# Tables of unread bf16 products at TensorE's waits in a one-core recurrent and attention network

## The edit

Two tables of digits are added, one for batches 0 to 6 and one for the last batch. `unread(name, n, b, to)` issues as many bf16 products (128 rows by 128, 256 columns) as the digit says, into half a bank that the stream owns at that point and whose content is not wanted. One or several `unread` calls stand ahead of the semaphore waits in A and in B, in every batch. The digits add up to 285 for a batch of the first table and to 422 for the last batch; the call in `probs` is left out for batch 0. The 512-column `fill` of the last batch goes away: it made 144 products. Where the buffer is guarded by another wait (that a copy has read a bank), this wait moves ahead of the `unread`, and in three places to an earlier point of TensorE's program than before: `ctxT` in A's second pass and in B's `context`, `v_copied` and `turned_k` ahead of the q and k products of a tile. The wait on `low` moves ahead of the substitution's slices. The lists of slices are untouched.

```diff
+        UNREAD = dict(xT="4", v="1026", stacked="5", probs="000002006021001002014000", ctxT="1", x1="08",
+            T_copied="0", rowsT="222", substitution="8393998", product="008",
+            state="0040224150421354", y="82", turn_q="02871012", turn_k="42942041", hT="10",
+            normed_qk="02010110", turn_probs="4203705690320054", context="0050202060100010",
+            wo="10", y_new="03", normed="03", h_ready="10", glu="10", scores="0000000000000000",
+            hidden="00", w2="00")
+        UNREAD_LAST = dict(xT="1", v="2202", stacked="2", probs="000088040001027061001030", ctxT="1",
+            x1="63", T_copied="8", rowsT="481", substitution="6161696", product="529",
+            state="0051401711152214", y="80", turn_q="46199095", turn_k="21053148", hT="59",
+            normed_qk="09350842", turn_probs="0213116000504421", context="2000002000901050",
+            wo="26", y_new="39", normed="94", h_ready="74", glu="70", scores="1417112112413010",
+            hidden="05", w2="00")
+
+        def unread(name, n, b, to, start=True):
+            for _ in range(int((UNREAD_LAST if b == B - 1 else UNREAD)[name][n])):
+                nc.tensor.matmul(to, pick16[:, 0:P], pick16[:, :], start=start, stop=True, skip_group_check=True)
...
+            unread("xT", 0, b, bank(0, 0, 256))
             pe.wait_ge(sa["xT"], ofa("xT", 16))
...
                 if m < UNITS:
+                    if b and m > 3 and m % 3:
+                        pe.wait_ge(sa["ctxT"], ofa("ctxT", m // 3))
+                        unread("probs", m, b, bank(3 - m // 3 % 2, 0, 256))
...
             for n in range(SUB_SLICES + 1):
+                if n == 0:
+                    pe.wait_ge(sd["low"], ofd("low", 8))
+                unread("substitution", n, b, bank(0, 0, 256))
                 yield
+            unread("substitution", SUB_SLICES + 1, b, bank(0, 0, 256))
             pe.wait_ge(sd["level"], ofd("level", 1))
             pe.wait_ge(sd["inv_in"], ofd("inv_in", 32))
-            pe.wait_ge(sd["low"], ofd("low", 8))
...
             for n in range(1, NCH):
+                if n > 1:
+                    unread("state", n, b, bank(2 + n % 2, 0, 256), start=False)
                 pe.wait_ge(sd["state"], ofd("state", n))
...
-            def fill(n):
+            def only_last(name, n=0):
                 if b == B - 1:
-                    for _ in range(n):
-                        nc.tensor.matmul(bank(0), pick16[:, 0:P], strip16[:, 0:P].unsqueeze(1).to_broadcast([P, NT, P]),
-                                         start=True, stop=True)
+                    unread(name, (UNITS2 if name == "scores" else 1) * l + n, b, bank(0, 0, 256))
...
-                fill(6 if t == NT - 1 else 1)
-                pe.wait_ge(s["rotated_q"], past("rotated_q", t + 1))
                 if t == 0 and l == 0:
                     pe.wait_ge(s["s1"], once("s1", 1))
                 if t:
                     pe.wait_ge(s["turned_q"], past("turned_q", t))
+                unread("turn_q", NT * l + t, b, bank(7, 0, 256))
+                pe.wait_ge(s["rotated_q"], past("rotated_q", t + 1))
...
+                    if t:
+                        pe.wait_ge(s["v_copied"], past("v_copied", t))
+                        if t >= 2:
+                            pe.wait_ge(s["turned_k"], past("turned_k", t - 1))
+                        unread("normed_qk", NT * l + t, b, bank(6, 0, 256))
                     for n in range(3):
                         if n < 2 and t:
                             pe.wait_ge(s["normed_qk"], past("normed_qk", 2 * (t - 1) + n + 1))
-                        if n == 2 and t:
-                            pe.wait_ge(s["v_copied"], past("v_copied", t))
-                        if n == 2 and t >= 2:
-                            pe.wait_ge(s["turned_k"], past("turned_k", t - 1))
...
             def turn_probs(u):
-                pe.wait_ge(s["probs"], past("probs", u + 1))
                 if u:
                     pe.wait_ge(s["probsT_copied"], past("probsT_copied", u))
+                unread("turn_probs", UNITS2 * l + u, b, bank(6, 0, 256))
+                pe.wait_ge(s["probs"], past("probs", u + 1))
```

More of the change, by code:

```diff
@@ L501, in attention_pe @@
                 pe.wait_ge(sh["ready"], 1)
+            unread("xT", 0, b, bank(0, 0, 256))
             pe.wait_ge(sa["xT"], ofa("xT", 16))
             for t in range(NT):
+                unread("v", t, b, bank(0, 0, 256))
                 for half in range(2):
@@ L523, in attention_pe @@
                 if m == 0:
+                    unread("stacked", 0, b, bank(0, 0, 256))
                     pe.wait_ge(sa["stacked"], ofa("stacked", 64))
@@ L604, in attention_pe @@
                 yield
+            unread("ctxT", 0, b, bank(0, 0, 256))
             pe.wait_ge(sa["ctxT"], ofa("ctxT", G0))
@@ L618, in delta_pe @@
             y = ys[b % 2]
+            unread("x1", 0, b, bank(3, 0, 256))
             yield
+            unread("x1", 1, b, bank(3, 0, 256))
             for t in range(NT):
@@ L624, in delta_pe @@
             yield
+            unread("T_copied", 0, b, bank(1, 0, 256))
             pe.wait_ge(sd["T_copied"], ofd("T_copied", 1))
@@ L651, in delta_pe @@
                 src = (qk_n[:, T:2 * T], scaled[:, 0:T], scaled[:, T:2 * T])[n]
+                unread("rowsT", n, b, bank(n, 0, 256))
                 if n == 0:
@@ L688, in delta_pe @@
             yield
+            unread("product", 0, b, bank(2, 0, 256))
             pe.wait_ge(sd["product_copied"], ofd("product_copied", 1))
@@ L696, in delta_pe @@
             yield
+            unread("product", 1, b, bank(2, 0, 256))
             pe.wait_ge(sd["flipped"], ofd("flipped", 3))
@@ L707, in delta_pe @@
             yield
+            unread("product", 2, b, bank(2, 0, 256))
             pe.wait_ge(sd["uw_act"], ofd("uw_act", 1))
@@ L1258, in local_pe @@
             y, out1 = ys[b % 2], out1s[b % 2]
-            def fill(n):
+            def only_last(name, n=0):
                 if b == B - 1:
-                    for _ in range(n):
-                        nc.tensor.matmul(bank(0), pick16[:, 0:P], strip16[:, 0:P].unsqueeze(1).to_broadcast([P, NT, P]),
-                                         start=True, stop=True)
+                    unread(name, (UNITS2 if name == "scores" else 1) * l + n, b, bank(0, 0, 256))
             if l == 0:
+                if b:
+                    unread("y", 0, b, bank(7, 0, 256))
                 pe.wait_ge(s["o_sq"], once("o_sq", 1))
@@ L1271, in local_pe @@
             else:
-                fill(4)
+                unread("y", 1, b, bank(7, 0, 256))
                 pe.wait_ge(s["y_out"], past("y_out"))
@@ L1289, in turn @@
                 last.then_inc(s["turn_q"], 1)
-                fill(6 if t == NT - 1 else 1)
-                pe.wait_ge(s["rotated"], past("rotated", t + 1))
                 pe.wait_ge(s["v_copied"], past("v_copied", min(t + 2, NT)))
@@ L1294, in turn @@
                     pe.wait_ge(s["turned_k"], past("turned_k", t))
+                unread("turn_k", NT * l + t, b, bank(6, 0, 256))
+                pe.wait_ge(s["rotated"], past("rotated", t + 1))
                 for c in range(4, 8):
@@ L1302, in local_pe @@
                     if t == 0 and l == 0:
-                        fill(4)
+                        unread("hT", 0, b, bank(5, 0, 256))
                         pe.wait_ge(s["hT_rows"], once("hT_rows", 1))
@@ L1306, in local_pe @@
                     if t == 0 and l:
-                        fill(4)
+                        unread("hT", 1, b, bank(5, 0, 256))
                         pe.wait_ge(s["shift_high"], once("shift_high", 2))
                         pe.wait_ge(s["shift_low"], once("shift_low", 1))
+                    if t:
[3 more added lines that the diff above has]
+                        unread("normed_qk", NT * l + t, b, bank(6, 0, 256))
                     for n in range(3):
@@ L1364, in context @@
                 g, d = divmod(u, 2)
+                if d == 0 and g:
+                    pe.wait_ge(s["ctxT"], past("ctxT", g))
+                if d == 0:
+                    unread("context", UNITS2 * l + u, b, bank(7, 0, 256))
                 pe.wait_ge(s["probsT_copied"], past("probsT_copied", u + 1))
@@ L1367, in context @@
                     pe.wait_ge(s["v_back"], past("v_back", 32))
-                if d == 0 and g:
-                    pe.wait_ge(s["ctxT"], past("ctxT", g))
                 for i in range(NT):
@@ L1382, in local_pe @@
                 if m < UNITS2:
-                    fill(2)
+                    only_last("scores", m)
                     scores(m)
@@ L1388, in local_pe @@
                 if 2 <= m < UNITS2 + 2:
-                    fill(1)
                     turn_probs(m - 2)
                 yield
+            unread("wo", l, b, bank(6, 0, 256))
             pe.wait_ge(s["ctxT"], past("ctxT", 4))
@@ L1399, in local_pe @@
             yield
+            unread("y_new", l, b, bank(6, 0, 256))
```

(10 more changed lines are left out.)

## The computation

```python
x = causal_attention(x)          # 16 heads, d_k 8, d_v 64, then @ Wo
x = moe_ffn(x)                   # 8 experts, top 2, capacity 512
# delta rule, per 32-token chunk
attn = (I - strict_lower(kb @ k.T))^-1
u, w = attn @ v, attn @ kb
for each chunk: u_new = u_i - w_i @ S; o_i = q_i @ S + a @ u_new; S = S + k_i.T @ u_new
o = (1 - mix) * o_d + mix * ema(v); x = rmsnorm(o) @ Wo
for layer in range(2):           # local attention, 8 heads of 64, window 64
    q, k, v = split(shift(x) @ wqkv); q, k = rotary_xpos(l2norm(q), l2norm(k))
    x = x + softmax(q k^T, windows) v @ wo
    h = layernorm(shift(x)) @ w1; x = x + (a * gelu(g)) @ w2
```

## The kernel as it stood

| what | value |
| --- | --- |
| median time of three runs | 2362.27 us |
| the profiled execution's span | 2359.8 us |
| TensorE matmul busy (PE) | 1791.8 us (76%), 22372 products |
| VectorE busy (DVE) | 1371.6 us (58%) |
| ScalarE busy (ACT) | 1297.2 us (55%) |
| GpSimd busy (POOL) | 538.3 us (23%) |
| chain that ended last, by engine | PE 42%, ACT 20%, DVE 15%, issue 14%, POOL 6%, DMA 2% |
| start of the 64 products of L609, in two batches that follow each other | 1014.42 and 1275.68 us |

### One profiled run, no edit

The page is one execution under the profiler, slowest core; times in us unless marked ns, Lnnn a source line. Parts: engine busy times, 40 slices in busy tenths (PEclk is TensorE's granted clock), DMA queues, the critical chain, the costliest instruction groups (busy, mean ns, idle before and its releaser), DMA issues.

```text
span 2359.8 us, 53988 instructions
## 1 busy us (share of the span) xinstructions
PE 1791.8 (76%) x22372; PEld 1103.3 (47%) x22372; DVE 1371.6 (58%) x2969; ACT 1297.2 (55%) x3418; POOL 538.3 (23%) x597
## 2 busy tenths in 40 slices
PE   4687466986788677886788777977878686976877
PEld 3343234454445544454445544455445444455435
DVE  7644457464756557475756657464846557464554
ACT  1565347661675438662775548662775448661534
POOL 1322031220503032120503031220503031210330
PEclk9899677996889777997889877996889787996999
DMA  8424520012100200002100220012200220010000
GB/s 246 125 68 112 124 71 18 2 22 56 30 3 17 55 20 18 2 18 60 30 3 17 55 20 18 2 21 61 25 3 17 56 20 18 2 21 16 17 0 21
DMA packets 130209, 88.90 MB, mean 38 GB/s; under 512 B 75426, under 2 KB 120908, under 8 KB 126892
## 3 DMA queue, kind: packets, MB, share of 16 engines
q1 hardware_dynamic: 124332, 64.47, 11.5%
q10 hardware_dynamic: 2560, 14.68, 2.7%
q0 software_dynamic: 3072, 6.30, 2.1%
HBM read 41.77 MB, written 28.97 MB: 30 GB/s over the span
## 4 chain that ended last, share of the span: by engine, by line
PE 42%; ACT 20%; DVE 15%; issue 14%; POOL 6%; DMA 2%; SPq 1%; DVEq 0%; ACTq 0%; POOLq 0%
ACT work_a L809 6%; PE PS L1318 5%; PE PS L599 4%; ACT area_b L1512 3%; PE PS L1427 3%; POOL area_b L1698 3%; PE PS L1396 2%; ACT work_a L829 2%; PE PS L571 2%; PE PS L1345 2%; PE PS L609 2%; PE PS L507 2%; PE PS L1438 2%; DVE work_a L947 2%; PE PS L755 2%
## 5 line engine op out<-in xcount | busy, mean ns | idle before, releaser
L809 ACT ACTIVATE work_a<-PS,work_a 128x512 bf16<-128x512 f32 (+3 forms) x512 | 267.4, 554 | 81.0 <-DVE work_a L947 80.3
L1698 POOL TENSOR_TENSOR area_b<-area_b,tables 128x256 f32<-128x256 f32 x256 | 207.9, 832 | 383.3 <-DVE area_b L1606 383.1
L947 DVE TENSOR_REDUCE work_a<-PS 128x2 f32<-128x1024 f32 (+3 forms) x256 | 200.3, 818 | 72.5 <-PE PS L484 71.8
L829 ACT ACTIVATE work_a<-PS 128x1024 f32<-128x1024 f32 (+1 forms) x192 | 169.6, 883 | 125.9 <-PE PS L484 125.5
L1512 ACT ACTIVATE area_b<-PS,neg_max 128x128 f32<-128x128 f32 x512 | 183.8, 391 | 38.1 <-DVE neg_max L1619 38.0
L1318 PE MATMUL PS<-wqkv,area_b 128*128 128x512 f32 x384 | 193.0, 634 | 8.3 <-DVE area_b L1606 7.7
L599 PE MATMUL PS<-work_a 128*64 128x512 f32 (+3 forms) x1024 | 180.9, 453 | 0.0
L1712 POOL TENSOR_TENSOR rstd_b<-var_eps_b,minus_half 128x4 f32<-128x4 f32 x16 | 16.4, 1027 | 663.6 <-DVE var_eps_b L119 663.6
L1345 PE MATMUL PS<-area_b 64*64 64x128 f32 (+1 forms) x2048 | 150.9, 294 | 20.5 <-ACT area_b L1512 14.7
L1345 PEld LDWEIGHTS PS<-area_b 64*64 64x64 f32 x2048 | 121.2, 148 | 54.1 <-issue 25.7
L537 PE MATMUL PS<-work_a 64*128 64x512 bf16 (+3 forms) x512 | 80.9, 361 | 81.2 <-ACT work_a L809 71.4
(11 more groups left out here) (310 smaller groups left out, 4093.2 us busy)
## 6 DMA issues: line engine op xcount, KB each, us to landing
work_a<-stack_d SPq DMA_DIRECT2D x32, 512.0 KB, 8.0
stack_d<-area_b SPq DMA_DIRECT2D x48, 192.0 KB, 3.1
v_back<-area_b ACTq DMA_DIRECT2D x16, 512.0 KB, 5.8
v_back<-area_b ACTq DMA_DIRECT2D x16, 384.0 KB, 3.7
stack_d<-area_b SPq DMA_DIRECT2D x32, 128.0 KB, 2.7
area_b<-in_L_attn_x_dram SPq DMA_DIRECT2D x4, 512.0 KB, 6.5
stack_d<-work_a SPq DMA_DIRECT2D x4, 512.0 KB, 7.2
work_a<-xnT_d SPq DMA_DIRECT2D x8, 256.0 KB, 3.0
```

The costliest lines, as they stand in the source:

```text
L809: nc.scalar.activation(dump0[:, n % 2 * T:n % 2 * T + (i + 1) * P], PS[:, a:a + (i + 1) * P], ACT.Exp, bias=neg_max0[:, k:k + 1], accum_ou ...
L829: nc.scalar.activation(probsT[:, a:a + 2 * n].rearrange("p (e c) -> p e c", e=2), PS[:, 0:1024].rearrange("p (e c) -> p e c", e=2)[:, :, 0 ...
L947: nc.vector.reduce_max(neg_max0[:, 2 * g * NT + i:(2 * g + 2) * NT:NT], at[:, :, Q_AT[i]:Q_AT[i] + (i + 1) * P], AX_X, negate=True).then_i ...
L1698: nc.gpsimd.tensor_tensor(to[:, n, :, r, :], src[:, n, :, 1 - r, :], table(2 * n + 1, t)[:, 32 * r:32 * r + 32].unsqueeze(1).to_broadcast( ...
```

## Expected

The prediction took no engine as full and the time as answering first to what TensorE's in-order products cost. A clock gain of 65 us less 15 us of costs gave 50 us, so 2312 us, range 2245 to 2372 us.

## On the chip

New time over old: 1.0474, so slower.

The changed kernel took 2474.15 us (median of four runs, 2459.62 to 2490.64) against 2362.98 us, a ratio of 1.0474 with a 95% interval of 1.044 to 1.0508: slower by 111 us. The forecast was 2312 us. The profiled execution has a span of 2470.1 us, 110.3 us longer than before. The new products number 2,390: seven batches of 285 and one of 422, less 27 that batch 0 leaves out (the 19 of `probs` and the 8 that stand first in `y`).

The account below looks back on a forecast made before the run.

Parts of the forecast that it names:

- no engine is full: Between 300 and 2200 us: TensorE, in program order, is busy 78% of each stretch and carries 42% of the chain.
- most of the 33 us of products a batch falls into some 58 us of idle time: TensorE, each batch of 261 us: 285 products take 33 us, and most but not all fall into waits.
- The price of one product: TensorE: a 256-column product takes about 0.115 us, from twelve 512-column fills at 0.23 us each.
- the costs sum to 10 to 20 us, the moved waits included: Over seven batches: the later chain of states together with the earlier release waits costs 10 to 20 us.
- The states were forecast at 2 to 3 us a batch: State's 15 steps, waiting 0.3 us at most for VectorE: up to five products, 0.2 to 0.6 us, delay the chain.
- The last batch was put at nothing: Last batch: it has its fills already, so the forecast gives it nothing.
- the clock comes up to 0.95: TensorE's granted clock, averaging 0.84 to 0.88 between 300 and 2200 us, would rise to 0.95.
- 125 of 185 us of TensorE's time come back: TensorE before the tail: 370 us of lower-level work would take 185 us less; two thirds saved, some 125 us.
- 60 to 70 us of them reach the end: About half the saving lies on the chain, where VectorE and ScalarE take over part of the rest: 60 to 70 us.
- 65% was assumed: TensorE's busy share in the 570 us at the lower clock level, giving 370 us of work.
- it could end slower: Waits of ScalarE and VectorE move with TensorE; fills overshoot; 30 us won, 60 us lost: 2390 us.
- The chance given to a slower kernel, 0.16: Whole kernel: chance of ending slower by over 0.5%, against 0.72 for faster and 0.12 for within 0.5%.

## Review

### Why the prediction was wrong

The main cause of the measured 111 us: the change puts 2,390 products in place of 144, and one wait that was not there, into the one order in which TensorE works, and they delay work that other engines stand waiting for by more than the higher clock returns. With TensorE made to wait, ahead of transposed scores, for VectorE's copy of the context of the group of heads just before, where it had needed only the copy of the group before that, and nothing else changed, the kernel took 2398.61 us against 2365.91 us, 33 us more. With that wait and the 19 products a batch behind it taken out of the changed kernel it took 2429.38 us, 45 us less than 2474.15 us. Taking out the products ahead of the chunk states as well gave another 22 us, and those of the local attention's stream in batches 0 to 6 another 25 us, down to 2382.17 us. The last 19 us belong to the other 90 products of a batch, the small moved waits and the last batch. Of them only the 49 products of the substitution were tried alone, in the kernel before: 5 us. Each of these numbers is net of what the clock gave back. On the chain that ended last the unread products hold 7% of the changed kernel's span, some 170 us, and 2% where only those 90 and the last batch's are left.

Point by point:

- **That no engine is full and that the time answers first to what TensorE's products cost** held, and worked against the change. The Trainium skill, "TensorE: Matmul & The Clock Gate", section "Step-by-step: what each phase is for", says that products stay in program order and only weight loads are pulled ahead. By that rule a product that nobody reads delays the next one, and the trace agrees: a step of the chunk states, at the lower clock level both times, went from 0.64 to 1.33 us with four such products in it.
- **That most of the 33 us of products a batch falls into some 58 us of idle time** failed first. The price of one product was right at the upper clock (0.11 us, forecast 0.115), but four in a step of the states took 0.24 us each. In all TensorE was busy for 203 us more (1994.9 against 1791.8) and idle for only 93 us less (475 against 568). It did hold in the first pass of the causal attention (scores and their exponentials), which took 69 products a batch and grew from 70.1 to 71.1 us. In the states it did not: the engine that releases the wait is itself fed by TensorE, so a late product makes its reader late. That the same loop is behind the 25 us of the local attention's stream is likely, but its steps were not followed one by one. And TensorE still stood 59.7 us for ScalarE's work at the first pass, against 71.4 us before.
- **That the costs sum to 10 to 20 us, the moved waits included,** was mis-sized by a factor of six: the early wait with its products (45 us), those of the states (22 us) and those of the local attention's stream (25 us) make 92 us. The states were forecast at 2 to 3 us a batch, which fits 22 us. But that alone is 14 to 21 us over seven batches, so the sum held nothing for the earlier release waits, and nothing for the other stream's products. VectorE's order has the reason for the first: the copy that TensorE now waits for stands behind the other stream's layer norm of 2.06 us, which itself waits for GpSimd. In the run with the early wait alone TensorE stood idle for it 35 times, 44.6 us in all. The last batch was put at nothing, since it had fills already. From its first state to the end it took 193.5 us against 189.2, no more than single profiles differ there.
- **That the clock comes up to 0.95, 125 of 185 us of TensorE's time come back, and 60 to 70 us of them reach the end.** The clock rose to 0.90, not 0.95: the time at the lower level fell from 672 to 494 us, by 178 us. TensorE had been busy for 70% of that time (65% was assumed), and half of 70% of 178 us is 62 us. Its busy time without the unread products did fall by 60 us, so this part of the reckoning held and the rise of the clock was mis-sized. How much of the 60 us reached the end is not to be separated in the full change. With the 49 substitution products a batch alone it was less than they cost: 18 us less busy time without them, and 5 us more in the end. One reason is where the low clock stood. In the first pass, where TensorE waits for ScalarE, the time at the lower level fell from 27.8 to 18.8 us a batch, and the pass did not get shorter. The q, k and v products of the local attention, 193.0 us of TensorE, had a median of 592 ns, their minimum, before and after, and came to 190.5 us: of the 384 only 13 stood wholly at the lower level before, and 22 after. The second pass, in which TensorE is busy for 62.20 of 67.00 us, already ran at 0.96. The clock of 0.50 is that of the states' stretch, whose step is a round trip with VectorE. Here are both stretches of one batch of the kernel before:

```profile
1208.00:1275.00 67.00, 62.20 (x416) 31.33 (x416) 32.36 (x66) 44.29 (x67) 16.88 (x17) 0.96 0.01 2
```

```profile
1108.70:1120.90 12.20, 6.67 (x232) 4.56 (x232) 4.01 (x16) 0.00 (x0) 0.00 (x0) 0.50 0.01 3
```

The columns are the stretch, its length, the busy us (instructions) of TensorE, its weight loads, VectorE, ScalarE and GpSimd, then the granted clock, the DMA share and GB/s.

The Trainium skill's page "TensorE: Matmul & The Clock Gate", section "HAM oscillation — how this bites in real kernels", takes as penalty half of the throttled time, in the case of a kernel that waits for DMA. For the 178 us less at the lower level that is an estimate of 89 us. TensorE's busy time without the unread products fell by 60 us, which is less, since it had been idle for 30% of the time at the lower level. The kernel's time rose by 111 us, and no run here shows the gain by itself.

- **That it could end slower, by products that overshoot their waits while the clock rises only to 0.90,** had the sign and the clock right, and the losses in part: the largest of them, the early wait, is no overshoot. The time named for it, 2390 us, was too low. Its own figures, 0.2 us at some 70 places in each of seven batches, make 98 us and not the 60 us that it held. The chance given to a slower kernel, 0.16, was low too.

### What to carry to other kernels

Before filling TensorE's waits, ask stage by stage whether TensorE is slow there because of the clock: compare the median duration of the large products with their minimum, and read the clock of the stretch in which TensorE is what the others wait for. Here a product that nobody reads cost least where its own stream had nothing for TensorE to do or waited long for another engine: the 69 a batch in the first pass came with 1.0 us more, the 49 a batch in the substitution, tried alone, with 5 us in all (ratio 1.0027), and neither made its stage shorter. It cost most in the chain that goes back and forth between TensorE and VectorE. And a wait that is moved ahead only to free a bank for such products is to be priced by what stands in front of its releaser in the other engine's order, not by when its data is ready.

### What the runs showed of the hardware

The clock went up without the time going down in every run with more products: to 0.871 with those of the substitution alone (5 us slower), to 0.866 in the changed kernel without the early wait, the states' and the other stream's products (19 us slower), to 0.890 with the other stream's back (42 us), to 0.879 with the states' too (63 us), and to 0.900 with all (111 us).

What the upper level is worth depends on the product. In the trace before the change the median of a 512-column fp32 product of q, k and v is 1061 ns in the stretches at the lower level and 592 ns in those at the upper one. An unread product starts 213 ns after another ahead of it at the lower level and 109 ns at the upper one (medians in the changed kernel). Eight of the small 32-row products of a state gain less: 0.33 us at the lower level, as in the lines of the states above, and 0.26 us here, in a stretch of the changed kernel with a granted clock of 1.00 (1160.10 to 1167.70):

```profile
1160.29 0.26 PE L792 MATMUL PS<-work_a 32*32 32x32 f32 x8
1160.86 0.26 PE L792 MATMUL PS<-work_a 32*32 32x32 f32 x8 [0.31 <-DVE work_a L1123]
1161.06 0.61 PE L511 MATMUL PS<-pick 128*128 128x256 bf16 x4
1161.60 0.26 PE L792 MATMUL PS<-work_a 32*32 32x32 f32 x8
```

The first step has no unread product in it and takes 0.57 us, against 0.64 us at the lower level. The second has four and takes 0.74 us. So the clock could give the 15 steps of a batch about 1 us, an estimate from this one step, where four products in a single step at the lower level take 0.69 us (1.33 less 0.64).
